# Gated attention and product-key FFN on 8 cores: last row statistics on VectorE, FFN keys in four parts, similarities one tile ahead, expert inputs in portions of three

## The chip, the cores and the metric

The kernel runs on the 8 cores of one Trainium2 chip, as one program on all of them. The metric is the device time of the slowest core in microseconds (us). TensorE (PE) does matmuls, VectorE (DVE) and ScalarE (ACT) elementwise work and reductions, GpSimd (POOL) elementwise work, SyncE (SP) issues the DMAs.

## The reference

The input x has 128 sequences of 64 tokens with 128 features. Two gated blocks follow one another:

```python
x = x + jnp.tanh(g_xattn[0]) * _L0_xattn_ref(_layernorm(x, axis=-1), ctx_1024, ctx_1024, ...)
x = x + jnp.tanh(g_ffn[0]) * _L0_ffn_ref(_layernorm(x, axis=-1), gamma, beta, w_q, keys, key_in, key_out)
```

The first is cross attention with 16 heads of 8 features, a bias linear in the distance of positions, and a mask. The second is a product-key FFN. Its batch norm is over all 8192 tokens; then per token and head two similarities with 32 keys each, the best 8 of each, the best 8 of their 64 sums, and 8 of 1024 experts per head:

```python
mu = jnp.mean(x, axis=0)
var = jnp.mean(jnp.square(x - mu), axis=0)
xn = (x - mu) * jax.lax.rsqrt(var + BN_EPS) * gamma + beta
q = (xn @ w_q.T).reshape(b, n, 2, h, kd).transpose(2, 0, 1, 3, 4)
sim = jnp.einsum('pbnhd,hkpd->pbnhk', q, keys)
s, i = jax.lax.top_k(sim, k)
...
scores, pk = jax.lax.top_k(all_scores, k)
...
o = jnp.einsum('bnd,bnhkd->bnhk', inputs, w_down)
o = jax.nn.gelu(o, approximate=False) * jax.nn.softmax(scores, axis=-1)
return jnp.einsum('bnhk,bnhkd->bnd', o, w_up)
```

## The kernel before

All 8192 tokens lie in SBUF as X, 64 tiles of 128 tokens (T = 64), in 16 groups of four (NG = 16). The cores do not talk to each other: as the batch norm needs the statistics of all tokens, every core computes the attention of all 64 tiles, its own 8 (OWN) first, and only the FFN for its own 8. So the work has two stages.

**Attention.** Each engine has its own program, and the order is written by hand: on every engine a function step(k) is called for k = 0 to 67, and engines wait for each other by semaphores. In step k TensorE computes the scores of tile k, the values of tile k-2 (L930), the output projection of tile k-4 (attn_wo, L942, into the PSUM place wo_place), transposes the probabilities of tile k-1 (L918) and the attended tile k-3 (attn_turn, L937). VectorE takes the row maximum (L1212), subtracts it (L1189), divides (attended, L1195 to L1200), adds the output projection to X (residual, L1205) and takes the row's statistics (x2_stats, L1110, bn_stats). ScalarE copies out of PSUM and takes the exponentials (L761, L766, L722). GpSimd turns the statistics of a group of four tiles into mean and 1/sqrt (ln_variance and ln_root, L474 to L500) and normalises the tiles (L508). TensorE transposes a normalised group (z_turn, L890), VectorE takes the batch statistics of it per feature (z_statistics, L1146), and for the own tiles ScalarE keeps the transposed group as ZT. The steps k = 64 to 67 only drain: they have no scores.

**Between the stages.** TensorE multiplies the FFN's query weights with its keys into one matrix (ffn_keys, L950, 16 matmuls into PSUM bank 3), which ScalarE copies to W2 (L775). TensorE transposes the last group (z_turn(15)); two of its tiles are normalised by VectorE (last_normalise, L1129), two by GpSimd. VectorE takes its batch statistics, aggregates all of them (L1242), adds epsilon (L1243); GpSimd takes the power -1/2 (L585); six small VectorE operations make scale and shift (L1245 to L1251).

**FFN.** Per own tile i, ScalarE scales and shifts the tile (normed, L799), TensorE computes its similarities (sims, L1043) into bank i % 2, ScalarE copies them out (L820), and VectorE picks: 16 MAX8 (L1326) and 16 index searches (L1339) per tile, then 8 of each over the sums (L1348, L1295), which GpSimd forms (L601). Beside it run the expert inputs: 16 units expert_in(m) of two matmuls (L1013), into banks 4 and 5 in turn, each followed by a GELU on ScalarE (L810). After that the picks are turned into gathering matrices, and expert outputs are computed (L1269, L1058, L1077, L1384).

TensorE's order in the FFN's first tiles is set by sims:

```python
for k in range(G4):
    i = G4 * g + k
    pe.wait_ge(xs_ok, i + 1)
    ...
    pe.matmul(PS[:, k % 2, :], xs[k % 2], W2, start=True, stop=True).then_inc(sim_ps, 1)
    if g == 0:
        for m in range(4 * k, 4 * k + 4):
            expert_in(m)
```

A float32 matmul stands in the trace as two passes (two MATMULs).

## Time and profile before

| | |
|---|---|
| median of 3 runs | 444.18 us (443.62 to 444.82) |
| the profiled execution's own time | 444.02 us |
| its span, core 2 (slowest) | 441.9 us |
| spans of all cores | 433.5 to 441.9 us |
| busy: PE / DVE / ACT / POOL | 350.3 / 378.6 / 262.9 / 239.3 us |

The span goes from the first to the last instruction of a core. PE and PEld are TensorE's matmuls and weight loads. Busy shares are means over stages that have different limits: in the attention stage, up to about 302 us, all engines are busy; after it they are not. The chain that ended last is the profile's own list of what released what, followed back from the last instruction. The granted clock is the share of full speed that TensorE had (1.00 is 2.4 GHz, 0.50 is 1.2 GHz).

### The profile page before, as it was taken

How to read it: one execution, taken by the hardware profiler on the slowest of the kernel's cores; microseconds unless marked ns; L12 is line 12 of the kernel's file. 1: busy time of each engine (PE TensorE's matmuls, PEld its weight loads, DVE VectorE, ACT ScalarE, POOL GpSimd, SP SyncE). 2: the span in 40 equal slices, each digit the busy share in tenths (PEclk: the TensorE clock that was granted, in tenths of full speed). 3: DMA queues.
4: the chain of work that ended last, by engine and by line, in shares of the span. 5: the costliest groups of instructions: out<-in, count | busy, mean ns of one | idle time of the engine just before them, and what ended most of it. 6: DMA issues, size and time to landing. Idle time of an engine off the chain costs nothing.

```text
span 441.9 us, 15057 instructions; the slowest of 8 cores (433.5 to 441.9 us)
## 1 busy us (share of the span) xinstructions
PE 350.3 (79%) x5684; PEld 287.4 (65%) x5684; DVE 378.6 (86%) x1305; ACT 262.9 (59%) x561; POOL 239.3 (54%) x495
## 2 busy tenths in 40 slices
PE   0468999999999998999999988888694131749885
PEld 0225787787887786787787877778472031639875
DVE  5448899998999999899999989973599999999972
ACT  2147888987888887888988885550474111311110
POOL 5841758887788878778778735425113654100000
PEclk9999999998899999999999999996699565657669
DMA  6546743854754764753553435400000000000000
GB/s 166 134 126 184 197 147 73 203 139 95 180 128 86 182 151 86 180 145 104 138 130 97 115 110 118 165 3 1 1 1 1 1 1 1 1 4 1 15 15 25
DMA packets 54487, 40.33 MB, mean 91 GB/s; under 512 B 7440, under 2 KB 46352, under 8 KB 54416
## 3 DMA queue, kind: packets, MB, share of 16 engines
q1 hardware_dynamic: 54416, 39.38, 35.4%
q8 instruction: 46, 0.75, 0.8%
q14 instruction: 25, 0.20, 0.2%
HBM read 29.92 MB, written 9.18 MB: 88 GB/s over the span
## 4 chain that ended last, share of the span: by engine, by line
PE 38%; DVE 30%; ACT 17%; issue 10%; POOL 2%; DMA 2%; SPq 0%; ACTq 0%; DVEq 0%; POOLq 0%
PE PS L918 8%; PE PS L930 8%; ACT AR L766 5%; DVE A L1269 5%; PE PS L942 4%; PE PS L862 4%; DVE AR L1339 4%; ACT AR L709 4%; ACT AR L761 4%; DVE AR L1189 3%; DVE AR L1212 3%; PE PS L902 2%; PE PS L870 2%; DVE AR L1326 2%; PE PS L1077 2%
## 5 line engine op out<-in xcount | busy, mean ns | idle before, releaser
L761 ACT ACTIVATE AR<-PS 128x512 f32<-128x512 f32 x128 | 69.6, 595 | 42.8 <-PE PS L918 42.3
L1212 DVE TENSOR_REDUCE AR<-PS 128x16 f32<-128x1024 f32 x64 | 77.7, 1214 | 9.8 <-PE PS L908 9.7
L1189 DVE TENSOR_TENSOR AR<-PS,AR 128x512 f32<-128x512 f32 x128 | 82.5, 686 | 2.2
L930 PE MATMUL PS<-AR 128*64 128x18 f32 x2048 | 72.3, 213 | 13.9 <-ACT AR L761 6.6
L930 PEld LDWEIGHTS PS<-AR 128*64 128x64 f32 x2048 | 66.7, 139 | 18.9 <-ACT AR L761 11.3
L766 ACT ACTIVATE AR<-AR 128x512 f32<-128x512 f32 x128 | 73.6, 631 | 0.0
L918 PE MATMUL PS<-idf,AR 128*128 128x128 f32 x512 | 68.4, 278 | 0.7 <-issue 0.7
L918 PEld LDWEIGHTS PS<-idf,AR 128*128 128x128 f32 x512 | 59.6, 144 | 1.0 <-issue 0.8
L508 POOL TENSOR_SCALAR AR<-X,ln_mean,ln_rstd 128x128 f32<-128x128 f32 x114 | 49.9, 449 | 1.7
L1269 DVE TENSOR_TENSOR A<-AR,iota 128x4096 f16<-128x4096 f16 x16 | 36.9, 2309 | 0.0
L839 ACT ACTIVATE AR<-PS 128x512 f16<-128x512 f32 x16 | 9.4, 595 | 41.0 <-PE PS L1058 41.0
L942 PE MATMUL PS<-AR 128*128 128x128 f32 x128 | 31.9, 332 | 2.2 <-DVE X L1205 0.7
L908 PEld LDWEIGHTS PS<-AR 64*128 64x128 f16 x1024 | 27.9, 113 | 6.9 <-issue 0.5
L535 POOL TENSOR_SCALAR AR<-AR 128x512 bf16<-128x512 int32 x16 | 31.2, 1953 | 1.4
L491 POOL TENSOR_TENSOR ln_pow<-ln_var,minus_half 128x8 f32<-128x8 f32 (+1 forms) x19 | 27.9, 1467 | 1.5
L908 PE MATMUL PS<-AR 64*128 64x64 f16 x1024 | 28.6, 195 | 0.0
L902 PE MATMUL PS<-idb,AR 64*128 64x512 bf16 x128 | 26.9, 398 | 1.7 <-DMA AR<-q_d 1.3
L1058 PEld LDWEIGHTS PS<-AR,A 64*128 64x128 f16 x1024 | 18.6, 114 | 14.8 <-DVE A L1269 12.4
L1058 PE MATMUL PS<-AR,A 64*128 64x16 f16 x1024 | 19.8, 176 | 10.3 <-DVE AR L1378 9.2
L1027 PE MATMUL PS<-idh,planes 128*128 128x128 f16 x80 | 8.1, 295 | 24.4 <-POOL planes L636 13.3
L870 PE MATMUL PS<-A 128*128 128x512 f16 x48 | 14.5, 416 | 15.0 <-DVE A L1161 12.0
L529 POOL TENSOR_TENSOR A<-AR,A 128x512 f16<-128x512 f32 x13 | 15.1, 1164 | 19.7 <-ACT AR L683 19.7
(132 smaller groups left out, 748.9 us busy)
## 6 DMA issues: line engine op xcount, KB each, us to landing
AR<-k_d SPq DMA_DIRECT2D x96, 64.0 KB, 3.1
AR<-q_d SPq DMA_DIRECT2D x96, 64.0 KB, 4.2
X<-in_x SPq DMA_DIRECT2D x8, 512.0 KB, 9.2
AR<-in_ctx_T SPq DMA_DIRECT2D x16, 256.0 KB, 5.6
AR<-in_mask_T SPq DMA_DIRECT2D x8, 512.0 KB, 6.8
k_d<-AR SPq DMA_DIRECT2D x16, 256.0 KB, 2.9
q_d<-AR SPq DMA_DIRECT2D x16, 256.0 KB, 3.6
AR<-kpos_d SPq DMA_DIRECT2D x16, 128.0 KB, 5.2
```

The source lines that it names most:

```text
L508: pool.tensor_scalar(dst[:, t, :], X[:, G4 * g + t, :], ln_mean[:, n % 2, i:i + 1], ln_rstd[:, n % 2, i:i + 1], ALU.add, ALU.mult).then_in ...
L761: act.activation(e_sb[:, 512 * n:512 * n + 512], PS[:, 5 + n, :], ACT.Copy).then_inc(e_T_sb, 1)
L766: act.activation(e[:, 512 * n:512 * n + 512], e[:, 512 * n:512 * n + 512], ACT.Exp, scale=1.0 / SCORE).then_inc(probs, 1)
L902: pe.matmul(PS[:, 3 + n, :].rearrange("p (h k) -> p h k", k=S), mb[par][r, t], idb[r, r].unsqueeze(1).broadcast_to([64, HG, S]), start=Tru ...
L908: last = pe.matmul(PS[:, 3 + n, S * h:S * h + S], Qp[par][r, h].rearrange("p c s t -> p (c s) t")[:, :, t], Kp[par][r, h, t], start=False, ...
L918: last = pe.transpose(PS[:, 5 + n, c * P:c * P + P], E[i % 2][:, 2 * p:2 * p + 2, :].rearrange("p h k -> p (h k)"), idf)
L930: last = pe.matmul(PS[64 * c:64 * c + 64, 7, 18 * p:18 * p + 18], ET[i % 2][:, p, 64 * c:64 * c + 64], Vt[g % VBUFS][:, t, c, p], start=Tr ...
L942: pe.matmul(wo_place(i), aT, WoT, start=True, stop=True).then_inc(wo_ok, 1)
L1058: last = pe.matmul(PS[:, 2 * (n % RING) + a, 2 * LO * t:2 * LO * t + 2 * LO], A[r, n % A_SLOTS, u, :, k], Bm[p % 2].rearrange("p u c l k - ...
L1189: dve.tensor_tensor(E[i % 2][:, hs, :], PS[:, 3 + n, :].rearrange("p (h k) -> p h k", k=S), rows(smax[:, hs], S), ALU.subtract).then_inc(s ...
L1212: dve.tensor_reduce(smax, PS[:, 3:5, :].rearrange("p b (h k) -> p (b h) k", k=S), AX.X, ALU.max).then_inc(max_ok, 1)
L1269: dve.tensor_tensor(A[:, n % A_SLOTS], of_unit(hi16[:, p], gi).unsqueeze(2).broadcast_to(shape), iota.unsqueeze(1).broadcast_to(shape), AL ...
```

## The change

Statistics of the last group (tiles 60 to 63). VectorE takes mean and variance of each tile as its residual is done (last_row_stats), GpSimd takes one power for the four, VectorE makes 1/sqrt of it and normalises three tiles, GpSimd one. GpSimd's ln_variance, ln_root and normalise for that group are gone.

FFN keys in four parts of four matmuls: part 0 at the end of TensorE's step 64, part 1 at the end of step 65, parts 2 and 3 where all stood. In step 66 the transpose of the attended tile 63 comes ahead of the output projection of tile 62. The last four output projections alternate between banks 4 and 5 and wait for one residual less.

The batch norm's last operations are five in another order, with the mean negated while GpSimd takes the power.

Expert inputs and similarities. expert_in(0) comes ahead of the last z_turn, expert_in(1) and (2) behind it, and their GELUs ahead of the first normed. Then two similarities follow each other directly, and each further one comes behind three units instead of four; the loops run per tile.

```diff
+        def portion(i):
+            at = EARLY + PORTION * i
+            return range(min(at, 4 * (OWN // 2)), min(at + PORTION, 4 * (OWN // 2)))
...
-            return PS[:, 7, 2 * P:3 * P] if i < T - 4 else PS[:, 4, 0:P]
+            return PS[:, 7, 2 * P:3 * P] if i < T - 4 else PS[:, 4 + i % 2, 0:P]
...
-            for g in range(NG + 2):
+            for g in range(NG + 1):
...
+            pool.wait_ge(lv_ok, 1)
+            pool.tensor_tensor(last_pow, last_var, minus_half.broadcast_to([P, G4]), ALU.pow).then_inc(lp_ok, 1)
+            pool.wait_ge(lr_ok, 1)
+            wait(pool, z_T, NG - 2)
+            pool.tensor_scalar(znb[(NG - 1) % 2][:, 0, :], X[:, T - G4, :], last_mv[:, 0, 0:1], last_rstd[:, 0:1], ALU.subtract,
+                               ALU.mult).then_inc(zn_ok, 1)
...
-            normed(0, 0)
...
+            for m in range(EARLY):
+                gelu(m)
+            act.wait_ge(bn_ok, 1)
+            normed(0, 0)
+            normed(1, 1)
+            for i in range(OWN):
+                sim_out(i)
+                if i + 2 < OWN:
+                    normed(i + 2, i % 2)
+                for m in portion(i):
+                    gelu(m)
+                if i == G4 + 1:
+                    exponentials(0)
...
-                wait(pe, x2_ok, i)
+                wait(pe, x2_ok, i if i <= T - 4 else i - 1)
...
+                if k == T + 2:
+                    attn_turn(k - 3)
                 if 4 <= k:
                     attn_wo(k - 4)
                 if 1 <= k < T + 1:
                     probs_T(k - 1)
-                if 3 <= k < T + 3:
+                if 3 <= k < T + 2:
                     attn_turn(k - 3)
+                if k in (T, T + 1):
+                    ffn_keys(k - T)
...
-            ffn_keys()
-            z_turn(NG - 1, 2)
+            ffn_keys(2)
+            ffn_keys(3)
...
+            pe.wait_ge(x2_ok, T - 1)
+            expert_in(0)
+            z_turn(NG - 1, 2)
...
-            sims(0)
-            sims(1)
+            for m in range(1, EARLY):
+                expert_in(m)
+            similarity(0)
+            similarity(1)
+            for i in range(OWN):
+                for m in portion(i):
+                    expert_in(m)
+                if i + 2 < OWN:
+                    similarity(i + 2)
...
+            def last_row_stats(i):
+                j = i - (T - G4)
+                dve.wait_ge(x2_ok, i + 1)
+                ch.link(dve.bn_stats(last_stats[:, j:j + 1, :], X[:, i:i + 1, :]))
+                ch.add(dve.bn_aggr(last_mv[:, j], last_stats[:, j]))
...
+            def last_variance():
+                ch.settle()
+                dve.tensor_scalar(last_var, last_mv[:, :, 1], EPS, None, ALU.add).then_inc(lv_ok, 1)
...
-                for t in range(2, G4):
...
+                ch.link(dve.scalar_tensor_tensor(last_tmp, last_pow, -0.5, last_pow, ALU.mult, ALU.mult))
+                ch.link(dve.tensor_tensor(last_tmp, last_tmp, last_var, ALU.mult))
+                dve.scalar_tensor_tensor(last_rstd, last_tmp, 1.5, last_pow, ALU.add, ALU.mult).then_inc(lr_ok, 1)
...
+                for t in range(1, G4):
...
+            ch.link(dve.tensor_scalar(minus_mean, mean_c, -1.0, None, ALU.mult))
...
+            ch.add(dve.scalar_tensor_tensor(tmp, y, -0.5, y, ALU.mult, ALU.mult))
+            ch.link(dve.tensor_tensor(y, y, gamma_c, ALU.mult))
             ch.link(dve.tensor_tensor(tmp, tmp, var_c, ALU.mult))
-            ch.link(dve.scalar_tensor_tensor(y, tmp, 1.5, y, ALU.add, ALU.mult))
...
+            ch.link(dve.scalar_tensor_tensor(scale_c, tmp, 1.5, y, ALU.add, ALU.mult))
+            dve.scalar_tensor_tensor(shift_c, scale_c, minus_mean, beta_c, ALU.mult, ALU.add).then_inc(bn_ok, 1)
```

How TensorE's instructions follow each other from step 64 to the second similarity, before (one row is one run of equal matmuls of a line; L918 probabilities, L930 values, L937 attended tile, L942 output projection, L890 last two z_turn, L950 keys, L1043 similarity, L1013 expert inputs):

```order
L918 MATMUL PS<-idf,AR 128x128 x8
L937 MATMUL PS<-idf,attn 128x128
L930 MATMUL PS<-AR 64x18 x16
L942 MATMUL PS<-AR 128x128
L937 MATMUL PS<-idf,attn 128x128
L942 MATMUL PS<-AR 128x128
L937 MATMUL PS<-idf,attn 128x128
L942 MATMUL PS<-AR 128x128
L890 MATMUL PS<-idf,AR 128x128 x4
L950 MATMUL PS<-A 128x32 x16
L890 MATMUL PS<-idf,AR 128x128 x4
L1043 MATMUL PS<-W,AR 128x512
```

The row after these is L1013 with eight matmuls (four units). The same place now, where L937 is the probabilities, L949 the values, L956 the attended tile, L961 the output projection, L970 the keys, L909 z_turn, L1040 the expert inputs, and L1073 the similarity:

```order
L937 MATMUL PS<-idf,AR 128x128 x8
L956 MATMUL PS<-idf,attn 128x128
L970 MATMUL PS<-A 128x32 x4
L949 MATMUL PS<-AR 64x18 x16
L961 MATMUL PS<-AR 128x128
L956 MATMUL PS<-idf,attn 128x128
L970 MATMUL PS<-A 128x32 x4
L956 MATMUL PS<-idf,attn 128x128
L961 MATMUL PS<-AR 128x128 x2
L909 MATMUL PS<-idf,AR 128x128 x4
L970 MATMUL PS<-A 128x32 x8
L1040 MATMUL PS<-ZT,kinT 128x256 x2
```

Half of the keys moved into the tail, the last two output projections stand together, and one unit stands ahead of the last z_turn; behind that follow four matmuls of L1040 and two of L1073.

ScalarE from the copy of W2 to the second copy of similarities, before (L775 W2, L799 normed, L820 copy of similarities, L810 GELU):

```order
L775 ACTIVATE W<-PS 128x512
L799 ACTIVATE AR<-ZT,bn 128x128 x2
L820 ACTIVATE AR<-PS 128x512
L810 ACT_TABLE_LOAD
L810 ACTIVATE AR<-PS 128x512 x4
L799 ACTIVATE AR<-ZT,bn 128x128
L820 ACTIVATE AR<-PS 128x512
```

and now (L796 W2, L828 GELU, L819 normed, L835 copy of similarities):

```order
L796 ACTIVATE W<-PS 128x512
L828 ACT_TABLE_LOAD
L828 ACTIVATE AR<-PS 128x512 x3
L819 ACTIVATE AR<-ZT,bn 128x128 x2
L835 ACTIVATE AR<-PS 128x512
L819 ACTIVATE AR<-ZT,bn 128x128
L828 ACTIVATE AR<-PS 128x512 x3
L835 ACTIVATE AR<-PS 128x512
```

The table load and three GELUs moved ahead of the first two normed, and three GELUs instead of four stand between the two copies.

## Rows read from the trace of the kernel before

**Rows 1.** The page, 40 slices of the span: granted TensorE clock in tenths.

```profile
PEclk9999999998899999999999999996699565657669
```

**Rows 2.** Cores: span and mean granted clock.

```profile
core 0: 441.8 us, clock 0.862
...
core 2: 441.9 us, clock 0.893
core 3: 437.6 us, clock 0.892
```

**Rows 3.** Chain of waits, core 2: start us, us, what.

```profile
302.63 6.67 PE PS L950 x32
309.30 0.92 PE PS L890 x4
...
310.97 0.60 DVE bn L1242
...
312.48 0.17 DVE bn L1245
...
313.64 0.50 ACT AR L799
314.19 2.09 PE PS L1043 x2
316.30 0.60 ACT AR L820
...
366.26 0.11 issue
```

**Rows 4.** Timeline, TensorE, tail of attention: start us, us, engine, line [idle before <-releaser].

```profile
296.70 0.27 PE L937 MATMUL PS<-idf,attn 128*128 128x128 f32 x1
297.66 1.11 PE L930 MATMUL PS<-AR 128*64 128x18 f32 x32 [0.69 <-ACT AR L761]
...
300.01 0.46 PE L942 MATMUL PS<-AR 128*128 128x128 f32 x2 [0.71 <-DVE X L1205]
300.31 0.27 PE L937 MATMUL PS<-idf,attn 128*128 128x128 f32 x1
301.01 0.77 PE L942 MATMUL PS<-AR 128*128 128x128 f32 x2 [0.43 <-ACT AR L722]
```

**Rows 5.** Timeline, VectorE and GpSimd, statistics of the last group.

```profile
302.20 0.29 DVE L1110 BATCH_NORM_STATS2 ln_in<-X 128x6 f32<-128x128 f32 x1
...
304.30 1.04 POOL L491 TENSOR_TENSOR ln_pow<-ln_var,minus_half 128x4 f32<-128x4 f32 x1
...
306.56 0.93 POOL L508 TENSOR_SCALAR AR<-X,ln_mean,ln_rstd 128x128 f32<-128x128 f32 x2
```

**Rows 6.** Timeline, first tiles of the FFN.

```profile
316.91 1.28 ACT L810 ACT_TABLE_LOAD   x1
316.98 1.59 DVE L1326 MAX8 AR<-AR 128x8 f32<-128x32 f32 x16 [3.38 <-ACT AR L820]
...
320.69 1.02 PE L1043 MATMUL PS<-W,AR 128*128 128x512 f32 x2
...
321.55 3.71 PE L1013 MATMUL PS<-ZT,kinT 128*128 128x256 f32 x16
...
322.45 1.59 DVE L1326 MAX8 AR<-AR 128x8 f32<-128x32 f32 x16 [0.46 <-ACT AR L820]
```

**Rows 7.** Stretches of core 2: us, PE, PEld, DVE, ACT, POOL busy, clock, DMA.

```profile
299.20:301.70 2.50, 1.36 (x7) 1.08 (x7) 1.57 (x6) 0.55 (x2) 1.01 (x3) 0.79 0.01 3
302.40:305.80 3.40, 3.40 (x19) 3.40 (x17) 0.79 (x2) 0.00 (x0) 2.66 (x10) 0.50 0.00 0
316.30:318.20 1.90, 1.90 (x7) 1.51 (x7) 1.22 (x13) 1.88 (x2) 0.00 (x0) 0.63 0.00 0
```

**Rows 8.** Core 3, weight loads of the keys: ns min/median/max, first and last start.

```profile
L950 PEld LDWEIGHTS PS<-A x32: 190/192/192, 299.2 to 302.7; 128*128 128x128 f32 x32
```

**Rows 9.** Core 0, one stretch, columns as in rows 7.

```profile
322.00:326.00 4.00, 4.00 (x16) 3.12 (x15) 3.94 (x48) 2.23 (x4) 0.94 (x4) 0.81 0.00 0
```

More of the change, by code:

```diff
@@ L516, in normalise_z @@
                 wait(pool, z_T, g - 1)
-                normalise(znb[g % 2], g, z_stats_at(g), range(G4) if g < NG - 1 else range(2), zn_ok)
+                normalise(znb[g % 2], g, z_stats_at(g), range(G4), zn_ok)
             def q_low(g):
@@ L811, in gelu, with sim_out @@
                                ACT.Gelu).then_inc(gel_sb, 1)
-            def select(g, first=False, second=False, last=False):
-                for k in range(G4):
-                    i = G4 * g + k
-                    if not (last and k == G4 - 1):
-                        normed(i + 1, (k + 1) % 2)
-                    wait(act, sim_ps, i + 1)
-                    wait(act, idx_ok, i - 1)
-                    act.activation(sim[k % 2].rearrange("p a h k -> p (a h k)"), PS[:, k % 2, :], ACT.Copy).then_inc(sim_sb, 1)
-                    if first:
-                        for m in range(4 * k, 4 * k + 4):
-                            gelu(m)
-                    if k == 1 and not first:
-                        exponentials(g - 1)
-                        if not second:
-                            lists_out(g - 2)
-            select(0, first=True)
-            select(1, second=True, last=True)
+            def sim_out(i):
+                wait(act, sim_ps, i + 1)
+                wait(act, idx_ok, i - 1)
+                act.activation(sim[i % 2].rearrange("p a h k -> p (a h k)"), PS[:, i % 2, :], ACT.Copy).then_inc(sim_sb, 1)
+            for m in range(EARLY):
[11 more added lines that the diff above has]
+                    exponentials(0)
             picks_out(OG - 2)
@@ L940, in attn_wo, with ffn_keys @@
                 pe.wait_ge(attn_T_sb, i + 1)
[L941 removed]
+                wait(pe, x2_ok, i if i <= T - 4 else i - 1)
                 pe.matmul(wo_place(i), aT, WoT, start=True, stop=True).then_inc(wo_ok, 1)
[L944 to L951 removed]
+            def ffn_keys(part):
+                if part == 0:
+                    pe.wait_ge(in_f, 32)
+                    pe.wait_ge(shifted, 2 * T)
+                for n in range(FH // 2 * part, FH // 2 * part + FH // 2):
+                    a, h = divmod(n, FH)
+                    last = pe.matmul(PS[:, 3, n * NK:n * NK + NK], wfn[:, n, :], keyT[:, a, h, :], start=True, stop=True)
+                if part == 3:
+                    last.then_inc(w2_ps, 1)
             pe.wait_ge(wkv_ok, 2)
@@ L1034, in picks_turn, with similarity @@
                 last.then_inc(picks_T, 1)
-            def sims(g):
-                for k in range(G4):
-                    i = G4 * g + k
-                    pe.wait_ge(xs_ok, i + 1)
-                    if i == 0:
-                        pe.wait_ge(w2_sb, 1)
-                    wait(pe, sim_sb, i - 1)
-                    pe.matmul(PS[:, k % 2, :], xs[k % 2], W2, start=True, stop=True).then_inc(sim_ps, 1)
-                    if g == 0:
-                        for m in range(4 * k, 4 * k + 4):
-                            expert_in(m)
+            def similarity(i):
+                pe.wait_ge(xs_ok, i + 1)
+                if i == 0:
+                    pe.wait_ge(w2_sb, 1)
+                wait(pe, sim_sb, i - 1)
+                pe.matmul(PS[:, i % 2, :], xs[i % 2], W2, start=True, stop=True).then_inc(sim_ps, 1)
             def place(n):
```

47 lines of the change are left out of this document (26 added, 21 removed).

## The prediction

> **What bounds the kernel now.** I read the cores first [rows 2]: cores 0 and 2 end last, at 441.8 and 441.9 us, and core 2 is the one profiled; the other six end 3 to 8 us earlier. The execution was timed at 444.02 us, so 2.1 us lie around the span; the median of the runs shown, 444.18 us, is 0.16 us above it. Below, every sum is made against 444.02.
>
> Then the chain of waits between the end of attention and the end [rows 3]. The reader is to see three stretches. Up to 302.5 us it runs through the last tiles of attention. From 302.5 to 317 us it runs through one thing after another, with no engine busy throughout: the FFN keys on TensorE (6.67 us), the last transposes, the batch statistics, a power on GpSimd, five small VectorE operations, the first similarity, its copy. From the first MAX8 on [rows 6] it is VectorE without a break until 366.26 us [rows 3], but for one wait of 0.46 us before tile 1 [rows 6]. VectorE has no slack in that third stretch, and what follows it hangs on it: so each microsecond by which the first MAX8 starts earlier, and the 0.46 us, should come off the end, and nothing that TensorE, ScalarE or GpSimd do in the shade of VectorE there counts.
>
> Last I read the granted clock [rows 1] and [rows 7]: full (2.4 GHz) through attention, half (1.2 GHz) on core 2 from about 301 us to about 317.7 us (0.63 from 316.30 to 318.20). Three parts of this stretch are TensorE work, so the clock sets their price.
>
> **The change, part by part.**
>
> (a) Keys. Two of four parts go into the tail of attention, two stay. The 16 matmuls show as 32 passes in 6.67 us at 1.2 GHz [rows 3], so the part left costs 3.34 us and the last transposes can come 3.33 us earlier.
>
> (b) The two moved parts. Each is 8 passes: 0.86 us at 2.4 GHz, 1.7 us at 1.2 GHz (core 3 loaded such weights in 192 ns each, 32 of them from 299.2 to 302.7 us [rows 8], against 6.67 us on core 2). The first stands behind the transpose at 296.70 us and ahead of the values that begin at 297.66 us after 0.69 us idle [rows 4]: it delays them by 0 to 0.2 us at 2.4 GHz and by 1.0 us at 1.2 GHz. The second stands between the transposes of tiles 62 and 63. The latter can start at 299.61 us, but before it stood behind an output projection that waited 0.71 us for a residual, and began at 300.31 us [rows 4]; now that projection comes after it, writes the other of two banks and waits for the residual one tile further back. With the keys in between, the transpose starts at about 300.1 us, and the last projection again at about 301.0 us [rows 4]. I take 0 for the tail; at 2.4 GHz the bounds are a gain of 0.7 us (the whole wait) and a loss of 0.2 us; the price at 1.2 GHz is a rival below.
>
> (c) One expert unit (expert_in(0), 4 passes) comes ahead of the last transposes. Sixteen passes took 3.71 us at full clock [rows 6], 0.23 us each; at 1.2 GHz 4 passes are some 1.75 us. Gain of (a) and (c) together: 3.33 - 1.75 = **1.6 us**. The last transposes begin at 309.30 - 1.6 = 307.7 us.
>
> (d) The row statistics. Now the last bn_stats ends at 302.49 us; GpSimd's variance, power (1.04 us) and root follow, and the last normalised tile is there at 307.49 us [rows 5]. It had slack, as the keys held TensorE until 309.30 us. With (a) it would have none, so (d) is needed for (a). New: bn_aggr over 6 numbers (not in the trace; between 0.15 us, the small operations, and 0.60 us, the step of the aggregate over 96; I take 0.2, as it has few elements), an addition 0.2, handing over 0.15, the power 1.04, three small steps of 0.2, three normalisations of 0.3: 302.5 + 3.1 = 305.6 us, 306.0 at most. That is 1.7 us before TensorE is free. It costs nothing, and gains nothing by itself: its cover is (a) and (c). Three aggregates lie in VectorE's idle time of the tail.
>
> (e) Batch statistics: 312.48 to 313.64 us is six chained operations [rows 3] of 0.19 us each. Five are left, and the first two don't wait for each other; the negated mean is made while GpSimd computes the power. **0.3 us.**
>
> (f) The first similarity. ScalarE loads the GELU table and does three GELUs ahead of the batch norm's scaling. The load (1.28 us) stood behind the first copy [rows 6] and now lies beside the last transposes. TensorE does units 1 and 2 after these transposes, while VectorE has the batch statistics; before, it did nothing from 310.2 to 314.19 us. If its clock is back at 2.4 GHz by about 309.5 us (see below), unit 2 ends at 310.7 us, its GELU at 311.4 us, and batch norm is ready at 313.64 - 1.6 - 0.3 = 311.75 us: nothing is late. The similarity took 2.09 us at 1.2 GHz [rows 3] and 1.02 us when the clock was full [rows 6]: **1.05 us** gained.
>
> (g) The second similarity. Its copy on ScalarE came after the table load and four GELUs, and VectorE waited 0.46 us for it [rows 6]; now it comes after three. Counted from the first similarity's end, it is out after 0.85 (the similarity) + 3 x 0.9 (the units) + 2 x 0.6 (last GELU and copy) = 4.8 us at full clock. VectorE wants it after 0.7 + 5.0 = 5.7 us: the first MAX8 starts 0.7 us after the similarity, and the wait began 5.0 us later [rows 3, 6]. **0.46 us** gained. Later tiles need three GELUs (2.7 us) per 5.9 us of VectorE: no wait.
>
> Sum: 1.6 + 0.3 + 1.05 + 0.46 = 3.4 us; 444.02 - 3.4 = 440.6, and with half of the 0.16 us to the median added, here and in the rivals, 440.7 us.
>
> **The clock.** It decides (f). On core 2 it was 0.50 until 316.30 us and back by about 317.7 us [rows 7]; what TensorE had done until then was one similarity and some expert units, from 314.19 us on [rows 3]. Through the keys and the transposes ahead of that it had stayed at 0.50 [rows 7]. In the new order an expert unit starts at about 306 us, transposes and unit 1 follow, and the same 3.5 us of work are done at 309.5 us. The sum needs it back before 312.3 us. On core 0 the granted clock was 0.81 from 322 to 326 us [rows 9]. The Trainium skill (TensorE: Matmul & The Clock Gate, Part 1, on the peak-current limiter) says that a die is held at 13/16 of the clock once three of its cores do dense matmuls; the trace's 0.81 on core 0 agrees. By that rule term (f) would be 0.85 instead of 1.05 us, and the total 440.9.
>
> **Rivals.**
>
> *The full clock holds throughout.* Core 3 ran the keys at 2.4 GHz [rows 8] and ended 4.3 us earlier than core 2 [rows 2]. The moved keys make TensorE busier in the tail. Then keys and unit 0 end by 304.8 us and the statistics (305.6 us) set the start of the transposes: a gain of 3.65 us instead of 1.6, plus 0.5 for faster transposes, in all 6.0 us: 438.1 us. Against it: on core 2 the clock stayed at 0.50 while the keys kept TensorE busy [rows 7].
>
> *The clock is back late.* If it is still 1.2 GHz at the first similarity, units 1 and 2 take 1.7 us each, the third GELU ends at 312.6 us, 0.85 us after batch norm is ready, and (f) turns from +1.05 to -0.85. If it comes back right after, 1.6 + 0.3 - 0.85 + 0.46 = 1.5 us are left: 442.6. If it stays low through three more units, they and the second similarity are 6.8 us, the second copy is out 8.0 us after the first similarity, and VectorE waits 2.3 us instead of 0.46: 1.6 + 0.3 - 0.85 - 1.8 = -0.8 us, 444.9 us, which is no change. The same page (section on how the clock oscillates) says that pauses between bursts of matmuls throw the gate back to half. Here that is the pause of 1.6 us between unit 2 and the first similarity; by it the result is 442.6 to 444.9; no row of before shows such a pause after expert inputs.
>
> *Slower: half clock from the first keys part on.* If the clock falls by 297 us instead of 301, the first part holds up the values by 1.0 us and the second the last transposes and projections by 1.1 us; both lie on the path. With the late copy of the rival above: 444.9 + 2.1 = 447.0 us. It decides at the point where a keys part in the tail takes 1.7 us. Against it: on core 2 the clock was full until about 300.6 us, and by then both parts are done.
>
> *The change doesn't do what it says:* if the end were set by another wait, a shift would be absorbed. After 322.45 us no idle time of VectorE is left to absorb it, so I give this no chance of its own.
>
> **How the numbers follow.** Forecast 440.7 us: 0.55 (its own range 439.5 to 442). Full clock throughout, 438.1: 0.15. Late clock, mild, 442.6: 0.13; hard, 444.9: 0.11. Slower, 447.0: 0.06. The range 438.0 to 443.4 us leaves out the last two cases, 0.17, and takes in both bounds of (b) around the forecast. A measurement can tell 0.3% (1.3 us) from no change, so faster is below 442.85: 0.55 + 0.15 + 0.10 of the 0.13 = 0.80; within 0.3%: 0.03 + 0.11 = 0.14; slower: 0.06.
>
> **What the new profile would show.** Keys parts in the tail at 0.9 us each and the last residual at 301.8 us again; the last transposes starting 1.6 us sooner after the last residual and released by TensorE's own unit 0, not by VectorE; the third GELU over before batch norm is ready; the first similarity in 1.0 us; no idle time of VectorE before tile 1; from the first MAX8 to the end the same time as before less 0.46 us. I am wrong if the residual is later by over 0.5 us, if the first similarity takes 2 us, or if VectorE waits for the second copy.

## The result and the profile after

The changed kernel took 439.33 us (median of 4 runs, 437.88 to 440.69) against 444.11 us for the kernel before on the same chip (443.62 to 444.82). The ratio is 0.9891, with a 95% interval of 0.9848 to 0.9933: faster by 1.1%, 0.7 to 1.5. The forecast was 440.7 us.

The profiled execution took 437.88 us, the lowest of the four. Its page and its cores, in answer to [rows 1, 2]:

```profile
span 436.1 us, 15057 instructions; the slowest of 8 cores (432.7 to 436.1 us)
...
PEclk9865999999999999999999999996897555657669
```

```profile
core 0: 435.4 us, clock 0.890
core 1: 434.2 us, clock 0.909
core 2: 436.1 us, clock 0.879
core 3: 432.7 us, clock 0.890
```

To see where the time went, each core's timeline is cut at three points: the start of the last residual (R), the start of the first MAX8 (M), the end. The table gives means over the 8 cores of one profiled execution; "z" is the start of the last transposes, "bn" the end of the batch norm's last operation, "copy" the start of the first copy of similarities.

| us, mean of 8 cores | R | R to z | z to bn | bn to copy | R to M | M to end | span |
|---|---|---|---|---|---|---|---|
| before | 298.21 | 6.60 | 4.51 | 2.69 | 14.48 | 125.35 | 438.04 |
| after | 298.11 | 4.69 | 4.13 | 1.92 | 11.43 | 124.73 | 434.26 |
| after less before | -0.10 | -1.91 | -0.38 | -0.77 | -3.05 | -0.62 | -3.78 |

So a core gained 3.8 us in the mean: 3.05 between the stages and 0.6 in the picking. The attention stage gained nothing: R is where it was. R differs from core to core by 5 to 7 us (294.8 to 301.8 before, 295.3 to 300.5 after), and as the metric is the slowest core, an execution whose slowest core has its R at 298.9 instead of 301.8 shows more than the change gave. That is the 5.8 us between the two spans of core 2, of which 2.9 lie ahead of R.

The profiled pair is one execution of each kernel. Over the four timed runs of the changed kernel the mean core span is 434.7 us; for the kernel before it is 439.1 to 439.4 us over 15 to 20 runs on each of three other chips, and 438.0 in the profiled execution. So the gain of a core is 3.8 us in the profiled pair and, compared across chips, about 4.5 us by the timed runs. Executions in which one die was clearly longer at a lower clock are left out of all these means and of the ratios.

The chain of waits of core 2 after the change, to be read against [rows 3] (columns: start us, us, what):

```profile
299.69 3.25 PE PS L970 x16
302.94 1.87 PE PS L1040 x4
304.81 0.85 PE PS L909 x4
305.66 3.11 PE PS L1040 x8
308.77 0.02 issue
308.80 0.60 ACT AR L828
309.39 0.39 ACT AR L819
309.78 0.04 issue
309.82 1.14 PE PS L1073 x2
```

Half of the keys (L970), unit 0 (L1040 x4) and the transposes (L909) follow each other, as forecast. Then the chain does not go through the batch statistics any more, but through units 1 and 2 at 1.2 GHz and the third GELU (L828): scaling (L819) starts 0.28 us after the batch norm is ready. The similarity (L1073) takes 1.14 us where it took 2.09 [rows 3]. The granted clock of core 2 in three of these stretches (columns as in [rows 7]; the clock is the third number from the end):

```profile
302.70:305.50 2.80, 2.80 (x11) 2.33 (x11) 0.10 (x1) 2.48 (x3) 0.02 (x1) 0.50 0.00 0
305.50:308.80 3.30, 3.26 (x9) 2.32 (x8) 2.06 (x9) 0.60 (x2) 0.57 (x1) 0.58 0.02 5
308.80:309.80 1.00, 0.00 (x0) 0.00 (x0) 0.20 (x1) 1.00 (x3) 0.00 (x0) 1.00 0.00 0
```

Core 0 shows another course. Its timeline from the statistics to the transposes (start us, us, engine, line; in brackets the idle time before, and what ended it):

```profile
302.43 0.73 PEld L1040 LDWEIGHTS PS<-ZT,kinT 128*128 128x128 f32 x4
302.46 1.11 PE L1040 MATMUL PS<-ZT,kinT 128*128 128x256 f32 x4
...
303.41 1.03 DVE L1178 TENSOR_SCALAR AR<-X,last_mv,last_rstd 128x128 f32<-128x128 f32 x3
303.48 0.88 POOL L602 TENSOR_SCALAR AR<-X,last_mv,last_rstd 128x128 f32<-128x128 f32 x1 [0.77 <-DVE last_rstd L1174]
304.55 0.42 PEld L909 LDWEIGHTS PS<-idf,AR 128*128 128x128 f32 x4 [1.39 <-POOL AR L602]
...
304.58 0.63 PE L909 MATMUL PS<-idf,AR 128*128 128x128 f32 x4 [1.02 <-DVE AR L1178]
```

Here the clock is 2.4 GHz (unit 0 takes 1.11 us, on core 2 it was 2.05), TensorE is done early and waits 1.0 us for the statistics. They start the transposes 4.06 us after R; on core 2 that was 5.72. Five cores (0, 1, 4, 6, 7) went this way, with 10.5 to 10.8 us from R to M, and three (2, 3, 5) the way of core 2, with 12.8 to 12.9. Before it was 13.6 to 15.2.

### The profile page after: what moved, and what is told of

It reads as the page before. It is cut to its first block, busy times and chain, and to the rows that moved or that the text cites. A ratio compares the mean times of both kernels' runs of the same rounds, so it can differ in the third digit from the quotient of the medians.

```text
span 436.1 us, 15057 instructions; the slowest of 8 cores (432.7 to 436.1 us)
## 1 busy us (share of the span) xinstructions
PE 344.0 (79%) x5684; PEld 284.0 (65%) x5684; DVE 379.8 (87%) x1314; ACT 263.0 (60%) x561; POOL 238.0 (55%) x483
## 4 chain that ended last, share of the span: by engine, by line
PE 37%; DVE 29%; ACT 18%; issue 9%; DMA 3%; POOL 2%; SPq 1%; ACTq 0%; DVEq 0%; POOLq 0%
PE PS L949 7%; PE PS L937 7%; ACT AR L787 6%; DVE AR L1393 5%; PE PS L961 4%; ACT AR L730 4%; DVE A L1323 4%; ACT AR L782 4%; PE PS L881 4%; PE PS L1104 3%; DVE AR L1238 3%; DVE AR L1261 3%; DVE AR L1380 3%; PE PS L921 2%; DVE AR L1349 2%
## 5 line engine op out<-in xcount | busy, mean ns | idle before, releaser
L949 PE MATMUL PS<-AR 128*64 128x18 f32 x2048 | 71.5, 212 | 12.8 <-ACT AR L782 6.4
L949 PEld LDWEIGHTS PS<-AR 128*64 128x64 f32 x2048 | 66.0, 138 | 17.8 <-ACT AR L782 11.0
L937 PE MATMUL PS<-idf,AR 128*128 128x128 f32 x512 | 66.9, 274 | 0.0
L937 PEld LDWEIGHTS PS<-idf,AR 128*128 128x128 f32 x512 | 58.3, 142 | 0.1
L523 POOL TENSOR_SCALAR AR<-X,ln_mean,ln_rstd 128x128 f32<-128x128 f32 x112 | 49.3, 453 | 1.6
L961 PE MATMUL PS<-AR 128*128 128x128 f32 x128 | 31.5, 328 | 1.6 <-ACT AR L743 0.4
L1058 PE MATMUL PS<-idh,planes 128*128 128x128 f16 x80 | 8.9, 312 | 26.9 <-POOL planes L657 16.8
L1085 PEld LDWEIGHTS PS<-AR,A 64*128 64x128 f16 x1024 | 18.6, 114 | 15.1 <-DVE A L1323 13.1
L506 POOL TENSOR_TENSOR ln_pow<-ln_var,minus_half 128x8 f32<-128x8 f32 (+1 forms) x18 | 26.9, 1493 | 1.4
L1058 PEld LDWEIGHTS PS<-idh,planes 128*128 128x128 f16 x80 | 8.4, 147 | 28.9 <-POOL planes L657 18.3
L889 PE MATMUL PS<-A 128*128 128x512 f16 x48 | 14.2, 409 | 14.5 <-DVE A L1210 11.5
```

Source lines behind the costliest of these rows:

```text
L523: pool.tensor_scalar(dst[:, t, :], X[:, G4 * g + t, :], ln_mean[:, n % 2, i:i + 1], ln_rstd[:, n % 2, i:i + 1], ALU.add, ALU.mult).then_in ...
L937: last = pe.transpose(PS[:, 5 + n, c * P:c * P + P], E[i % 2][:, 2 * p:2 * p + 2, :].rearrange("p h k -> p (h k)"), idf)
L949: last = pe.matmul(PS[64 * c:64 * c + 64, 7, 18 * p:18 * p + 18], ET[i % 2][:, p, 64 * c:64 * c + 64], Vt[g % VBUFS][:, t, c, p], start=Tr ...
L961: pe.matmul(wo_place(i), aT, WoT, start=True, stop=True).then_inc(wo_ok, 1)
L1085: last = pe.matmul(PS[:, 2 * (n % RING) + a, 2 * LO * t:2 * LO * t + 2 * LO], A[r, n % A_SLOTS, u, :, k], Bm[p % 2].rearrange("p u c l k - ...
```

## The experiments

All of them are read by the same cuts, since the total of a run carries the scatter of R; the cuts come from one profiled execution of each kernel. "Full" counts the cores that ran all keys behind the last attention step at 2.4 GHz. The ratio is that of the timed runs to runs of the kernel before on the same chip.

| us, mean of 8 cores | full | R to z | R to M | M to end | ratio (95%) |
|---|---|---|---|---|---|
| before | 2 | 6.60 | 14.48 | 125.35 | |
| before_again | 1 | 6.96 | 14.84 | 125.06 | |
| after | 5 | 4.69 | 11.43 | 124.73 | 0.989 (0.985 to 0.993) |
| keys_back | 2 (one nearly) | 8.19 | 15.07 | 124.68 | 0.998 (0.995 to 1.000) |
| keys_twice | 4 (nearly) | 7.36 | 14.17 | 124.55 | 0.996 (0.993 to 0.999) |
| keys_alone | 3 | 5.74 | 13.64 | 125.91 | 0.999 (0.995 to 1.004) |
| stats_back | 5 | 5.75 | 12.87 | 124.54 | 0.990 (0.987 to 0.993) |
| order_back | 7 | 4.07 | 11.82 | 125.74 | 0.992 (0.988 to 0.995) |
| unit0_behind | 7 | 4.07 | 12.37 | 124.51 | 0.989 (0.985 to 0.993) |
| bn_fewer | 4 | 4.89 | 11.72 | 124.91 | 0.987 (0.982 to 0.992) |
| portion4 | 6 | 4.48 | 11.16 | 125.00 | 0.989 (0.982 to 0.997) |
| keys_three | 7 | 4.07 | 10.80 | 124.93 | 0.991 (0.986 to 0.996) |
| early2 | 7 | 4.27 | 11.22 | 125.01 | 0.993 (0.989 to 0.998) |
| early2_behind | 6 | 4.07 | 11.66 | 124.76 | 0.995 (0.991 to 0.998) |

A second measure, without the cuts but from all timed runs, is the mean span of the 8 cores, less that of the kernel before on the same chip. It is -1.8 us for keys_back, -1.7 for keys_twice, -0.5 for keys_alone, -3.7 for stats_back, -3.4 for order_back, -3.8 for keys_three and early2, and -2.7 for early2_behind, each give or take 0.5 to 0.8 us (95%). For unit0_behind, bn_fewer and portion4, with four runs each, it is -4.1 to -4.3 us, give or take 0.9 to 1.3.

### The keys: work or clock

keys_back:

```diff
-                if k in (T, T + 1):
-                    ffn_keys(k - T)
...
-            ffn_keys(2)
-            ffn_keys(3)
+            for part in range(4):
+                ffn_keys(part)
```

> All four parts of the keys stand behind the last attention step again, the rest as in the change. Measured by the stretch from the last residual to the first MAX8, mean over the 8 cores (14.5 us before, 11.4 after). Theory 'keys as work': where the clock is 1.2 GHz the stretch grows by 3.3 us, where it is 2.4 GHz by 0.8 us (3.5 us of keys and 0.9 of unit 0 now end later than the statistics). Theory 'keys as clock': without them in the tail more cores fall to 1.2 GHz there (5 of 8 kept 2.4 GHz through the keys after the change, 2 before). If both hold: mean 14 to 15.5 us, time 2.5 to 4 us above the change. If only the first: 5 cores stay at 2.4 GHz, mean 13.2 us.

Keys and transposes of its core 4:

```profile
303.18 6.88 PE L970 MATMUL PS<-A 128*128 128x32 f32 x32
```

and of its core 6:

```profile
294.17 3.66 PE L970 MATMUL PS<-A 128*128 128x32 f32 x32
...
298.81 1.06 PE L909 MATMUL PS<-idf,AR 128*128 128x128 f32 x4
```

Six cores were like core 4, with 9.1 us from R to z, and had the whole gain between the stages taken from them and more (R to M 15.9 to 16.3 us). Core 6 had 4.87 us, and core 3 (3.97 us of keys) 5.86. Against the change that is +3.4 us at 1.2 GHz and +0.8 at 2.4, which shows the theory of the keys as work. Two cores instead of five at 2.4 GHz, and the mean of 15.1 us, within the expected 14 to 15.5, fit the theory of the clock as well. But this execution was a long one of its kernel: its cores took 438.7 us in the mean, and 437.7 over all ten timed runs.

keys_twice leaves the two parts in the tail in their place and computes all four behind it as well:

```diff
-            ffn_keys(2)
-            ffn_keys(3)
+            for part in range(4):
+                ffn_keys(part)
```

> As keys_back (all four parts behind the last attention step), but parts 0 and 1 are also computed in the tail, where the change has them, and their result is written again: 16 passes more on TensorE for nothing. Theory 'clock': work in the tail keeps the clock at 2.4 GHz through the last steps, so that the keys behind take 3.5 us instead of 6.7 on most cores. The last transposes start 4.9 us after the last residual there (9.1 us on six of eight cores in keys_back), mean stretch from residual to MAX8 12 to 13.5 us against 15.1, and the kernel is 1.5 to 3 us faster than keys_back although it does more. Rival: which cores fall to 1.2 GHz is chance or a matter of the attention before; then two of eight keep it, as in keys_back, and the stretch is 15.1 us.

Four cores ran the keys behind in 3.7 to 4.1 us, four in 6.9; R to M was 14.2 us, 0.9 less than in keys_back with 16 passes more on TensorE. The stretch shrank, but by less than expected. The timed runs show no gain at all: against the kernel before, keys_twice is 1.7 us and keys_back 1.8 us shorter in the mean core span, where 1.5 to 3 us between them had been expected. Four cores against two do not tell the clock from chance.

keys_alone is the kernel before with the keys in four parts, without the new place of the transpose of tile 63 and without the second bank:

```diff
+                if k in (T, T + 1):
+                    ffn_keys(k - T)
...
-            ffn_keys()
+            ffn_keys(2)
+            ffn_keys(3)
             z_turn(NG - 1, 2)
```

> The kernel before with one part of the change: keys in four parts, two of them in the tail. Theory: the old statistics of the last group now set the start of the last transposes, 5.75 us after the last residual on every core (before: 5.7 to 7.3), and nothing behind them changes: residual to MAX8 13.6 us on every core (before 14.5 in the mean), MAX8 to the end as before (125.3). Time 0.5 to 1.3 us below before. Rival: the parts in the tail delay the last residual (the old order keeps the output projection ahead of the transpose) by 0.2 to 1 us and nothing is left.

R to z was 5.73 to 5.76 us on all eight cores whatever their clock, and R to M 13.6, both as expected: the old statistics took over as the bound. The tail was not longer (last values to R: 3.8 to 4.5 us; 3.8 to 4.4 before). But M to the end was 125.9 us, as VectorE waited 1.0 to 1.3 us for the second copy on six cores (on two in the kernel before), and the timed ratio is 0.999: no gain. So 0.56 of the 0.84 us was given back in a wait that the change removes by its new order of units. The granted clock shows where the wait comes from: on the six waiting cores it was back only 16.0 to 16.8 us after R (14.1 to 18.6 before), while the first MAX8 now came 13.6 us after R, so more of the units ahead of the second copy ran at 1.2 GHz.

before_again is the kernel before, unchanged.

> The kernel before, once more, for eight more cores without keys in the tail. Theory 'clock': few cores keep 2.4 GHz through the keys (so far 2 of 8 before, 2 of 8 in keys_back; with keys in the tail 41 of 64 over eight kernels): 1 to 3 of 8, residual to MAX8 14.2 to 14.9 us in the mean, MAX8 to the end 125.3. Rival 'chance': 5 of 8, mean 14.1 us.

One core kept 2.4 GHz through the keys, core 5 through a small part of them. Taken together: with all keys behind the tail 5 of 24 cores (before, before_again, keys_back) ran the keys at 2.4 GHz or nearly; with two parts in the tail and the new order there, 47 of 64 (after, stats_back, order_back, unit0_behind, bn_fewer, portion4, early2, early2_behind). These counts are not quite alike, as the clock has 3.7 us to fall in one case and 1.9 in the other. At R itself, the same point for all, 8 of the 24 cores had the full clock and 47 of the 64. The order alone (keys_back) had 2 of 8, the parts alone (keys_alone) 3 of 8.

So the counts say that the pair keeps the clock up more often. It is not shown: there is one execution of each kernel, its cores need not be independent of each other, and the one direct test, keys_twice against keys_back, came out level in the timed runs. How the effect, if it is there, is shared between order and parts is open too.

### The statistics

stats_back gives GpSimd's mean, variance and root of the last group back, and leaves the rest:

```diff
-                if 4 <= k < T:
+                if 4 <= k:
                     x2_stats(k - 4)
-                if k >= T:
-                    last_row_stats(k - 4)
```

> The last group's statistics go the old way (GpSimd's mean, variance and root; VectorE only bn_stats; three tiles normalised by VectorE, one by GpSimd), the rest as in the change. Theory: the new statistics matter only on cores at 2.4 GHz, where the last transposes start 4.1 us after the last residual, and would start after 5.2 us; on cores at 1.2 GHz TensorE's own keys and unit 0 hold them until 5.7 us, so nothing changes. Mean stretch from residual to MAX8 +0.7 us (11.4 to 12.1), time +0.5 to 1.2. Rival: the statistics had slack everywhere, +0.0.

Core 4, at 2.4 GHz through the keys:

```profile
302.23 1.04 POOL L506 TENSOR_TENSOR ln_pow<-ln_var,minus_half 128x4 f32<-128x4 f32 x1
...
305.49 1.09 PE L903 MATMUL PS<-idf,AR 128*128 128x128 f32 x4 [2.69 <-DVE AR L1169]
```

TensorE waits 2.7 us for the statistics, and R to z is 5.74 to 5.76 us on all cores. For the cores at 1.2 GHz nothing changed, as expected; for the others it is +1.69 us, more than the 1.1 expected. The mean stretch grew by 1.4 us. Part of that is a second effect: after this longer wait the clock of cores 3 and 6 was 1.2 GHz at the first similarity (copy 2.1 us after its start, 1.2 on the others).

### Unit 0 ahead of the transposes

order_back puts units, GELUs and similarities in the order of before; on TensorE:

```diff
-            pe.wait_ge(x2_ok, T - 1)
-            expert_in(0)
             z_turn(NG - 1, 2)
...
-            for m in range(1, EARLY):
-                expert_in(m)
-            similarity(0)
-            similarity(1)
             for i in range(OWN):
-                for m in portion(i):
-                    expert_in(m)
-                if i + 2 < OWN:
-                    similarity(i + 2)
+                similarity(i)
+                if i == 0:
+                    pe.wait_ge(x2_ok, T)
+                if i < G4:
+                    for m in range(4 * i, 4 * i + 4):
+                        expert_in(m)
```

unit0_behind only swaps two steps:

```diff
-            pe.wait_ge(x2_ok, T - 1)
-            expert_in(0)
             z_turn(NG - 1, 2)
+            pe.wait_ge(x2_ok, T - 1)
+            expert_in(0)
```

> Units, GELUs and similarities in the order of before (no unit ahead of the last transposes or of the batch norm, four units behind each of the first four similarities), keys and statistics as in the change. Theory: the first similarity runs at 1.2 GHz again (2.1 instead of 1.15 us) where the clock was low, and VectorE waits 0.4 to 1.4 us for the second copy again; against that, the last transposes no longer wait for unit 0 on cores at 1.2 GHz (-1.6 us there). Mean stretch from residual to MAX8 between 11.0 and 12.0, from MAX8 to the end +0.6 us; in sum 0.5 to 1.5 us above the change. Rival: the new order gained nothing, +0.0 or less.

> Unit 0 behind the last transposes instead of ahead of them, all else as in the change. Theory: on cores at 1.2 GHz the transposes start 1.6 us earlier, but three units of 1.65 us and the third GELU then end some 6.6 us after the transposes began, and scaling starts 1.9 us later than batch norm is ready: net +0.2 us; on cores at 2.4 GHz three units (2.7 us) fit, and nothing changes (0.0). Mean stretch 11.4 to 11.6. Rival: unit 0 ahead costs its whole 1.65 us on the slow cores, mean -0.6 us.

Core 3 of unit0_behind kept 2.4 GHz through the keys. Its stretches from there on:

```profile
301.00:303.00 2.00, 0.27 (x3) 0.15 (x2) 1.43 (x6) 1.68 (x2) 1.23 (x2) 0.83 0.00 0
303.00:305.00 2.00, 1.77 (x7) 1.61 (x8) 0.73 (x2) 0.20 (x1) 0.01 (x1) 0.50 0.00 0
305.00:307.00 2.00, 2.00 (x6) 1.62 (x5) 1.07 (x6) 0.60 (x1) 0.57 (x1) 0.50 0.00 0
307.00:309.00 2.00, 2.00 (x6) 1.33 (x5) 0.55 (x4) 0.60 (x1) 0.00 (x0) 0.50 0.03 8
```

and its timeline:

```profile
303.23 1.08 PE L909 MATMUL PS<-idf,AR 128*128 128x128 f32 x4 [1.96 <-DVE AR L1178]
304.11 5.24 PE L1040 MATMUL PS<-ZT,kinT 128*128 128x256 f32 x12
...
307.43 0.22 DVE L1305 SCALAR_TENSOR_TENSOR bn<-bn,minus_mean 128x1 f32<-128x1 f32 x1
...
309.39 0.60 ACT L828 ACTIVATE AR<-PS 128x512 f32<-128x512 f32 x1 [1.03 <-PE PS L1040]
309.88 0.87 ACT L819 ACTIVATE AR<-ZT,bn 128x128 f32<-128x128 f32 x2
```

TensorE does nothing for 2 us while the statistics are made, the clock falls to 1.2 GHz, the three units take 5.2 us, and scaling starts 2.2 us after batch norm is ready. In unit0_behind and in order_back all eight cores were at 1.2 GHz between the end of the keys and the batch norm, those that had kept the clock through the keys too, ten of these fourteen from this pause on and four within 1.4 us behind it; in the changed kernel the cores that had kept the clock through the keys kept it until the batch norm as well (1.00 up to its end on cores 0, 1, 4, 6 and 7). Here is core 0 of the changed kernel in the same place:

```profile
302.30:303.60 1.30, 1.27 (x7) 0.81 (x6) 0.67 (x4) 0.92 (x2) 0.53 (x2) 1.00 0.00 0
303.60:306.30 2.70, 1.72 (x10) 1.62 (x11) 1.85 (x5) 1.74 (x3) 0.76 (x1) 1.00 0.00 0
306.30:309.00 2.70, 0.64 (x3) 0.21 (x2) 1.25 (x8) 1.43 (x4) 0.57 (x1) 1.00 0.02 6
```

So unit 0 has two sides. On a core at 1.2 GHz it delays the last transposes by its whole price (R to z 5.72 us instead of 4.07), but putting it behind them gains nothing either: the one such core of unit0_behind, core 2, began its transposes 1.66 us earlier, waited 1.9 us for the third GELU instead of 0.3, and had the same 12.80 us from R to M. Only with fewer units ahead of the scaling does the earlier start reach M: 11.44 and 11.49 us on cores 3 and 6 of early2_behind, 11.87 on core 0 of order_back. On a core at 2.4 GHz unit 0 costs nothing, as the statistics are later anyway, and the clock stays up over their wait: R to M 10.5 to 10.8 us instead of 11.6 to 13.1. The expectation of "nothing changes" there was wrong by 1.1 to 2.6 us, and the sum of both is +0.9 us in the mean. The timed runs (0.989) don't resolve that.

The other runs bear out that unit 0 holds the clock. Of the cores that had kept 2.4 GHz through the keys, these still had it when the batch norm was ready: with unit 0 ahead of a wait of 1.0 us, 19 of 22 (after, bn_fewer, portion4, early2); without it and a wait of 2.0 us, none of 20 (order_back, unit0_behind, early2_behind). The length of the pause alone is not the cause: keys_three (below) has unit 0 ahead of a wait of 1.9 us, and five of seven cores kept the clock. Core 6 of keys_three, its unit 0, its wait and the clock in it:

```profile
300.88 1.11 PE L1039 MATMUL PS<-ZT,kinT 128*128 128x256 f32 x4
...
303.90 0.63 PE L909 MATMUL PS<-idf,AR 128*128 128x128 f32 x4 [1.91 <-DVE AR L1177]
```

```profile
302.00:304.00 2.00, 0.10 (x1) 0.13 (x2) 1.51 (x6) 1.57 (x2) 0.90 (x2) 1.00 0.00 0
```

The length counts too: in stats_back unit 0 stands ahead of a wait of 2.7 us, and none of five cores had the full clock when the batch norm was ready. The Trainium skill (TensorE: Matmul & The Clock Gate, on how the clock oscillates) says that a wait between bursts of matmuls throws the clock back to half. The traces agree for the bursts of keys and transposes, with 1.00 ahead of the pause and 0.50 behind it, and agree only in part where unit 0 stands ahead of the pause.

In order_back the first similarity ran at 1.2 GHz on all eight cores (2.11 us to the copy), R to M was 0.4 us longer than in the change and M to the end 1.0, both in or near the expected sums. Its core 2:

```profile
308.59 2.07 PE L1066 MATMUL PS<-W,AR 128*128 128x512 f32 x2 [3.92 <-ACT AR L819]
```

### How many units, and where

portion4 changes the size of the portions:

```diff
-PORTION = 3
+PORTION = 4
```

early2 changes the number of units ahead, and early2_behind has this and the swap of unit0_behind:

```diff
-EARLY = 3
+EARLY = 2
```

> The change with portions of four units instead of three, so that four units and GELUs stand between the first and the second copy of similarities. Theory: at full clock the second copy comes 0.9 us later, 5.7 us after the first similarity, just when VectorE wants it; cores with a granted clock of 0.81 wait 0.5 us longer than the 0.4 to 0.6 us they wait now. MAX8 to the end 124.7 to 125.3 us in the mean (+0.2 to +0.6). Rival: the size of the portion doesn't matter as the table load is gone from this place: +0.0.

M to the end was 125.0 us, +0.27. Six cores had no wait at the second copy; cores 2 and 5, with the clock at 0.50 to 0.51 for two microseconds there, waited 1.3 and 1.6 us, where cores 1, 4 and 6 of the change waited 0.4 to 0.6. In both kernels it was a clock of 0.50 that made these cores wait, not the 0.81 of the expectation. Core 5:

```profile
316.54 1.59 DVE L1380 MAX8 AR<-AR 128x8 f32<-128x32 f32 x16 [1.58 <-ACT AR L835]
```

> The change with two units and GELUs ahead of the batch norm's scaling instead of three (unit 0 ahead of the last transposes, unit 1 behind). Theory: on cores at 1.2 GHz scaling no longer waits for the third GELU (batch norm to first similarity 0.58 instead of 0.8 us), on the others nothing changes; but with 1.65 us less work behind the transposes the clock is still 1.2 GHz at the first similarity on some of them (2.1 instead of 1.16 us). Mean stretch 11.3 to 11.9. Rival: the third unit is pure cost, mean 11.2.

> As unit0_behind, with two units instead of three ahead of the batch norm's scaling. In unit0_behind the clock fell on all eight cores while TensorE waited for the statistics, and the third GELU was 1.1 to 2.2 us late. Theory: with two units the GELU is 0 to 0.6 us late, but the clock, low again on all cores, is not back at the first similarity on most: 2.1 instead of 1.16 us; residual to MAX8 11.5 to 12.6 us on every core. Rival: it is back as in unit0_behind, 11.2 to 11.6 us.

In early2 the first similarity was at 1.2 GHz on four cores of eight (cores 2, 3, 4 and 5; on none of the eight in the changed kernel all the way, though it was partly so on two); core 5, the only one at 1.2 GHz through the keys, needed 13.5 us where such cores needed 12.8 to 12.9. The mean of 11.2 us is that of the rival, but seven cores had kept 2.4 GHz, and at equal clock it is not better than the change. early2_behind gave 10.6 to 12.4 us, 11.7 in the mean, inside the theory's range in the mean only. Both are timed above the change, with intervals that overlap it.

keys_three puts a third part into step 66:

```diff
-                if k in (T, T + 1):
+                if k in (T, T + 1, T + 2):
                     ffn_keys(k - T)
...
-            ffn_keys(2)
             ffn_keys(3)
```

> The change with a third part of the keys in the tail (end of step 66, between the last two output projections) and one behind. Theory: TensorE waits only 0.43 us there, so the last residual comes 0.5 us later at 2.4 GHz; behind it cores at 1.2 GHz gain 1.7 us (transposes 4.1 us after the residual instead of 5.7), cores at 2.4 GHz nothing, as the statistics hold them. Mean from the last values to MAX8: 4.4 + 10.5 to 11.5 us against 3.9 + 11.4, within 0.5 us of the change. Rival: the third part keeps the clock up on all eight cores, and the mean falls by 0.6 us.

R to z was 4.06 to 4.07 us on all eight cores: the statistics set it everywhere. Seven cores took 3.97 us from the last values to R (0.19 more than at full clock in the change, not 0.5); core 4, whose clock fell at about 298.3 us, took 5.23. From the last values to M the mean is 14.9 us against 15.3. The timed ratio, 0.991, can't be told from the change's 0.989. If there is something left here, it is 0.4 us, below what the totals resolve. The rival of a clock kept up on all eight cores failed on core 4.

### The batch norm's last operations

```diff
+            dve.wait_ge(in_g, 16 * 4)
             dve.wait_ge(z_stat, NG)
...
-            dve.wait_ge(bn_var, 1)
             dve.wait_ge(bn_pow, 1)
-            dve.wait_ge(in_g, 16 * 4)
```

> The change, with VectorE's wait for the gates' DMA moved ahead of the batch statistics and its wait for its own variance left out, as the wait for GpSimd's power implies it. The new order gained 0.09 us instead of 0.3: after the power VectorE started 0.20 us later, where it was 0.03 us before. Theory: the two extra waits cost this 0.17 us; from the last transposes to batch norm ready 4.24 us instead of 4.41 on cores at 1.2 GHz and 3.80 instead of 3.97 at 2.4 GHz. Rival: the gap has another cause and stays at 0.20 us. The total moves by less than can be measured either way.

The power and the VectorE operation behind it, on core 1, before the change, after it, and in bn_fewer:

```profile
305.20 0.55 POOL L585 TENSOR_TENSOR bn<-bn,minus_half 128x1 f32<-128x1 f32 x1 [3.19 <-DVE bn L1243]
305.79 0.16 DVE L1245 SCALAR_TENSOR_TENSOR bn<-bn 128x1 f32<-128x1 f32 x1 [0.73 <-POOL bn L585]
```

```profile
304.23 0.57 POOL L606 TENSOR_TENSOR bn<-bn,minus_half 128x1 f32<-128x1 f32 x1 [2.55 <-DVE bn L1296]
305.01 0.16 DVE L1301 SCALAR_TENSOR_TENSOR bn<-bn 128x1 f32<-128x1 f32 x1 [0.86 <-POOL bn L606]
```

```profile
302.53 0.57 POOL L606 TENSOR_TENSOR bn<-bn,minus_half 128x1 f32<-128x1 f32 x1 [2.98 <-DVE bn L1297]
303.21 0.16 DVE L1300 SCALAR_TENSOR_TENSOR bn<-bn 128x1 f32<-128x1 f32 x1 [0.76 <-POOL bn L606]
```

The gap behind the power is 0.04, 0.21 and 0.11 us, with one, four and two semaphores waited for ahead of the VectorE operation. So 0.10 of the 0.17 us goes with the two waits taken away, and the stretch from z to bn fell by 0.03 us only (3.97 to 3.94, 4.41 to 4.38), since the DMA's wait moved to the aggregate in front of it, which now starts 0.10 us behind the statistics instead of 0.03. The expected 0.17 was wrong; that each wait already satisfied costs some 0.05 us fits these gaps, and nothing else was tried for it.

## Why the prediction was right, and where it was not

The kernel became faster, mainly by the forecast mechanisms, and the forecast (440.7) is 1.4 us above the median. The sum said 3.4 us; a core gained 3.8 us in the mean. The closeness is in part luck. On core 2, the course that the sum was made for, 2.9 us came: 2.37 from R to M (15.17 to 12.80) and 0.5 behind M, as (e) and (f) were put too high. Cores at 2.4 GHz made up for it: from R to M the ones that had the full clock through the keys went from 13.6 to 10.5 or 10.8 us, and more cores were on that course. Point by point:

- **(a) and (c), keys less unit 0.** Forecast 1.6 us, for a core at 1.2 GHz. On core 2 R to z went from 7.30 to 5.72: 1.58. keys_back and unit0_behind show the two parts of it, 3.4 and 1.66. This holds for three cores of eight.
- **The clock in the tail.** The likeliest case was that the clock falls as before. This step failed: on five of eight cores it did not, and the rival of the full clock, given 0.15, was their course. Its gain was set a little high: from R to z 3.65 us off core 2's 7.30 would leave 3.65, and it was 4.06. With three cores on one course and five on the other, the median (439.33) lies between the forecast (440.7) and that rival (438.1). Its counterargument, that the keys on core 2 had not lifted a low clock, was about raising it; what mattered was whether it falls. Why it fell less often is not shown: the rival put it down to the keys in the tail, and the experiments do not settle that.
- **(b) the tail costs nothing.** Right: last values to R 3.99 before and 3.88 after, each part 0.98 us at 2.4 GHz where 0.86 was put down. The price at 1.2 GHz of a part in the tail showed once, in keys_three: 1.26 us for one part and the projections behind it. The slower rival (447.0) needed it twice; it did not come.
- **(d) the statistics.** Forecast 3.1 us from the last bn_stats to the last normalised tile; on core 2 VectorE's was 3.25 us (299.55 to 302.80). bn_aggr took 0.18 us, 0.2 was assumed. "Gains nothing by itself" holds on the cores at 1.2 GHz; on the others the statistics are the bound and stats_back makes it 1.69 us.
- **(e)** was the term sized worst: 0.3 forecast, 0.09 measured (z to bn 4.50 to 4.41), as the new order put four semaphores ahead of the first operation instead of one.
- **(f) the first similarity.** On core 2 0.95 us of the 1.05 came. But the clock was back only at about 308.3 us, 5.5 us after unit 0's start at 302.76, where 3.5 us had been carried over from before. Units 1 and 2 therefore took 3.3 us, and the third GELU held up scaling by 0.25. The net is 0.7.
- **(g) the second similarity.** 0.46 forecast. Core 2: M to end 124.92 to 124.42, 0.50. The mean is 0.62. The wait before tile 1 gave 0.5 of it, 0.70 to 0.18 us in the mean of the cores: two cores before waited 1.4 us, and three after still wait 0.4 to 0.6. Their clock fell 0.7 to 1.4 us after the start of the first similarity, behind the pause ahead of it. That is the oscillation the late-clock rival spoke of, with a smaller price in another place. The prediction's "no idle time" behind tile 1 was nearly so: VectorE has waits of 0.21 and 0.36 us there, the same before and after.

The term of 0.81 clock did not show: the first copy came 1.16 us after the similarity's start on six cores.

## What to carry to other kernels

Where a chain runs through short TensorE stretches with waits between them, the clock is part of the schedule. Independent work put into such a wait is free when the wait is set by another engine, and here it paid by keeping the clock. Put ahead of a step that TensorE itself holds up, it delays that step by its full time; whether that costs anything at the end depends on what the same work would hold up in its other place. Removing half of a bound is worth little until the next one is moved as well: the keys alone gave nothing measurable here (0.999), because the old statistics and the second copy were right behind them.

With a metric that is the slowest of eight cores, cut each core's timeline at fixed events and compare stretches. Single stretches here repeated within 0.03 us from core to core at equal clock, while totals scatter by 3 us; several of these experiments could be read only so. But one profiled execution shows only once how the clock fell; for a claim on how often it falls, set the mean core span of all timed runs beside it, as keys_twice shows.

## What was not expected of the hardware

A granted clock of 1.00 or 0.50 split the same instructions into two courses on cores of one execution: R to M 10.5 or 12.8 us. GpSimd needed 0.88 us for the one normalised tile (L602), where a tile in a run of four took 1.75 / 4 = 0.44 and the one tile of stats_back 0.50 (L523). Standing alone is thus not the reason, and what is stays open; it ends level with VectorE's three (1.03 us). And VectorE's start behind an awaited semaphore was 0.04, 0.11 and 0.21 us late with one, two and four semaphores ahead of the instruction.
